# Adding b2 on VectorE and scaling by gates on ScalarE in a mixture-of-experts block

**Profile.** How to read it: one execution, slowest core, us unless ns; L and a number is a source line. 1 busy time by engine, 2 the same in 40 slices (tenths; PEclk the granted TensorE clock), 3 DMA queues, 4 the chain that set the end, 5 groups by cost and what they waited for, 6 DMA issues and landing times.

```text
span 702.1 us, 25589 instructions
## 1 busy us (share of the span) xinstructions
PE 555.6 (79%) x9812; PEld 461.5 (66%) x9828; DVE 535.8 (76%) x1576; ACT 331.0 (47%) x821; POOL 401.0 (57%) x667
## 2 busy tenths in 40 slices
PE   2676899999926988888888888888866989999900
PEld 2445689999924766666667766666754879888800
DVE  6899777777725788899878999878864887777734
ACT  1232344554504556666666666645633545455400
POOL 3477777840127355777777777664553667665610
PEclk9986899999967899999999999999977999999965
DMA  7621364332211000111101101110001254333166
GB/s 217 182 62 50 107 179 124 90 90 87 77 37 32 18 18 18 33 34 33 33 25 31 33 28 33 33 30 14 16 17 51 75 141 116 93 81 90 58 180 191
DMA packets 65946, 50.12 MB, mean 71 GB/s; under 512 B 7996, under 2 KB 59452, under 8 KB 65830
## 3 DMA queue, kind: packets, MB, share of 16 engines
q1 hardware_dynamic: 57190, 30.70, 16.1%
q0 software_dynamic: 8640, 17.78, 7.9%
HBM read 25.28 MB, written 23.15 MB: 69 GB/s over the span
## 4 chain that ended last, share of the span: by engine, by line
PE 49%; DVE 29%; issue 6%; POOL 5%; ACT 4%; DMA 3%; SPq 3%; POOLq 0%; DVEq 0%; ACTq 0%
PE psum L1622 7%; PE psum L1722 5%; PE psum L1762 5%; DVE w1f L1073 5%; PE psum L1724 5%; PE psum L1723 5%; PE psum L1763 5%; PE psum L1761 5%; DVE krow L1103 3%; DVE qrow L1103 2%; PE psum L1711 2%; ACT w1f L819 2%; PE psum L1592 2%; DMA xn<-result_rows 2%; PE psum L1568 1%
## 5 line engine op out<-in xcount | busy, mean ns | idle before, releaser
L1351 DVE SCALAR_TENSOR_TENSOR rl<-psum,rh 128x512 f16<-128x512 f32 x156 | 104.6, 690 | 39.4 <-ACT rh L910 39.4
L1762 PE MATMUL psum<-w2l,rh 128*128 x624 | 115.7, 219 | 0.1
L1763 PE MATMUL psum<-w2h,rl 128*128 x624 | 115.7, 219 | 0.0
L1761 PE MATMUL psum<-w2h,rh 128*128 x624 | 113.1, 219 | 0.0
L910 ACT ACTIVATE rh<-psum 128x512 f16<-128x512 f32 x156 | 93.2, 597 | 40.1 <-PE psum L1724 35.4
L717 POOL DMA_INDIRECT result_rows<-ysb,y_row x78 | 74.8, 959 | 46.1 <-DVE ysb L1370 31.5
L1722 PE MATMUL psum<-gh,w1h 128*128 128x256 f16 x312 | 86.9, 279 | 5.7 <-DVE gl L1346 3.5
L1723 PE MATMUL psum<-gl,w1h 128*128 128x256 f16 x312 | 86.4, 277 | 0.0
L1724 PE MATMUL psum<-gh,w1l 128*128 128x256 f16 x312 | 86.4, 277 | 0.0
L670 POOL DMA_INDIRECT xn<-expert_rows,y_at_i x64 | 62.5, 977 | 31.4 <-DMA expert_rows<-ysb 16.4
L659 POOL DMA_INDIRECT first_rows<-xn,slot_i x64 | 62.8, 981 | 28.7 <-issue 18.9
(11 more groups left out here) (271 smaller groups left out, 1353.8 us busy)
## 6 DMA issues: line engine op xcount, KB each, us to landing
xg<-dispatch_rows SPq DMA_DIRECT2D x39, 130.0 KB
xg<-first_rows SPq DMA_DIRECT2D x39, 128.0 KB
expert_rows<-ysb SPq DMA_DIRECT2D x39, 128.0 KB
xn<-result_rows SPq DMA_DIRECT2D x32, 128.0 KB, 2.8
xres<-in_L_attn_x_dram SPq DMA_DIRECT2D x4, 512.0 KB, 6.2
w1f<-in_L_ffn_W_dram SPq DMA_DIRECT2D x1, 2048.0 KB, 9.2
out_dram<-xres SPq DMA_DIRECT2D x4, 512.0 KB, 3.5
result_rows<-ysb,y_row POOLq DMA_INDIRECT x78
```

Source lines behind the costliest of these rows:

```text
L1351: nc.vector.scalar_tensor_tensor(out=rl[:, u, 2 * h:2 * h + 2, :].rearrange("p j s -> p (j s)"), in0=z[2 * u + h], scalar=0.0, in1=rh[:, u ...
L1761: nc.tensor.matmul(o, rh[:, u, j, a], wh, start=False, stop=False)
L1762: nc.tensor.matmul(o, rh[:, u, j, a], wl, start=False, stop=False)
L1763: last = nc.tensor.matmul(o, rl[:, u, j, a], wh, start=False, stop=(j == HC - 1))
```

**Starting point.**

| what | us or share |
|---|---|
| median time | 700.75 |
| profiled execution: its time, its span | 703.83, 702.1 |
| TensorE, VectorE, ScalarE busy over the span | 79%, 76%, 47% |
| TensorE busy in 556 to 665 us and 80 to 198 us (the expert stages) | 106.69 of 109, 115.00 of 118 |
| second expert stage: starts of emptying, first and last tile (39 tiles) | 544.3, 665.9 |
| VectorE's wait for TensorE before a tile's emptying, second stage | about 0.18 to 0.24 |
| end, 671 to 702 us: DMA engines busy, rate | 0.73, 203 GB/s |

**Computes.**

```python
x = x + 0.5 * moe(layernorm(x), Wr, br, W1, b1, W2, b2)
x = x + attention(layernorm(x), Wq, Wk, Wv, Wo)
x = x + 0.5 * moe(layernorm(x), Wr, br, W1, b1, W2, b2)

def moe(x, Wr, br, W1, b1, W2, b2):
    ...
    logits = xt @ Wr + br
    top_vals, top_idx = jax.lax.top_k(logits, TOP_K)
    ...
    gate = jax.nn.softmax(sparse_logits, axis=-1)
    h = jax.nn.relu(jnp.einsum('td,edh->teh', xt, W1) + b1)
    y = jnp.einsum('teh,ehd->ted', h, W2) + b2
    out = jnp.einsum('ted,te->td', y, gate)
```

**Change tried.** VectorE now adds b2, held for all partitions in float32 and already scaled, while it empties a tile's PSUM; it reads the tile's expert number into a register for this. The two bias matmuls of a tile go. In the second mixture ScalarE multiplies the rows in `ysb` by the gates, in place, after that addition. At the end the rows are fetched in five pieces, ten transfers, each into its own place in SBUF, and ScalarE's queue stores five pieces. In the first layer normalisation, groups 2 and 3 of the four groups are normalised by ScalarE.

```diff
+        LAST = ((0, 8), (8, 16), (16, 24), (24, 28), (28, 32))
...
             def fetch_last(m):
-                wait_some(sp, added, B + m - LAST_U + 1 if m >= LAST_U else 0)
+                first, end = LAST[m]
                 for k in range(TOPK):
-                    sp.dma_start(y_last[:, m % LAST_U, k, :, :], ys_v[:, k, m * UT:(m + 1) * UT, :]
-                                 ).then_inc(fetched_last[m % LAST_U], 16)
+                    sp.dma_start(last_rows(m)[:, k, :, :], ys_v[:, k, first:end, :]).then_inc(fetched_last[m], 16)
...
+            def first_norm(m):
+
+                act.wait_ge(scales_done, 1)
+                for t in range(W[0]):
+                    c = m * W[0] + t
+                    last = nc.scalar.activation(row_of(0, m, 0, t)[:, 0:D - 1], xres[:, c, 0:D - 1], ACT.Identity,
+                                                bias=less_mean[:, c:c + 1], scale=rstd[:, c:c + 1])
+                last.then_inc(ln_done, 1)
...
+            def weigh_rows(t):
+
+                act.wait_ge(y_added, t + 1)
+                for h in range(SH):
+                    rows = ysb[:, t % YB, h, :]
+                    last = nc.scalar.activation(rows, rows, ACT.Copy, scale=meta[:, t, h, 1:2])
+                last.then_inc(y_done, 1)
+
             def last_batch(t, u):
...
                         relu(ffn, t + 1, 1 - u)
                     if ffn == 1:
                         last_batch(t, u)
+                        weigh_rows(t)
...
             expert_tiles(1)
+            for m, (first, end) in enumerate(LAST):
+                act.wait_ge(added, B + m + 1)
+                act.dma_start(out_v[:, first:end, :], xres[:, first:end, :]).then_inc(out_stored, 16)
...
             def result(ffn, t, u):
+
+                if t in PHASES[ffn] or t == 0:
+                    dve.wait_ge(table_done, tables_by(ffn, PHASES[ffn].index(t) + 1 if t else 0))
+                e = nc.values_load_multi_w_load_instructions(
+                    tab_e[0:1, t:t + 1], engines=(mybir.EngineType.DVE,), min_val=0, max_val=E - 1)[1][0]
+                bias = b2f[:, bass.ds(e, 1), :].broadcast_to([P, SH, D])
+                if ffn == 0:
+                    a, done = u, y_done
+                    wait_some(dve, rows_stored[u], (t - u) * 8)
+                else:
+                    a, done = t % YB, y_added
+                    wait_some(dve, stored[a], (t // YB) * 32)
+                    if t < PHASES[1][0]:
+                        nc.vector.tensor_copy(y_row[:, a, :], meta[:, t, :, 0])
+                    else:
+                        nc.vector.tensor_scalar(y_row[:, a, :], meta[:, t, :, 0], t_off[:, t:t + 1], None, ALU.add)
                 dve.wait_ge(y_full, ffn * TILES + t + 1)
...
-                for h in range(SH):
-                    last = nc.vector.tensor_scalar(ysb[:, a, h, :], y[u][:, h * D:(h + 1) * D],
-                                                   meta[:, t, h, 1:2], None, ALU.mult)
-                last.then_inc(y_done, 1)
+                nc.vector.tensor_tensor(ysb[:, a, :, :], y[u][:, 0:SH * D].rearrange("p (h d) -> p h d", d=D), bias,
+                                        ALU.add).then_inc(done, 1)
...
+            def add_last(m):
+
+                first, end = LAST[m]
+                xr, rows = xres[:, first:end, :], last_rows(m)
+                dve.wait_ge(fetched_last[m], 16 * TOPK)
+                nc.vector.tensor_tensor(xr, xr, rows[:, 0, :, :], ALU.add).then_inc(add_chain, 1)
+                dve.wait_ge(add_chain, B + m + 1)
+                nc.vector.tensor_tensor(xr, xr, rows[:, 1, :, :], ALU.add).then_inc(added, 1)
...
-            for m in range(1, UNITS[0]):
-                first_norm(m)
+            dve.wait_ge(ln_chain, 2 * LN_LINKS)
+            nc.vector.scalar_tensor_tensor(out=less_mean[:, rest], in0=mean[:, rest], scalar=-1.0, in1=rstd[:, rest],
+                                           op0=ALU.mult, op1=ALU.mult).then_inc(scales_done, 1)
+            first_norm(1)
...
                 for h in range(SH):
                     o = y[u][:, h * D:(h + 1) * D]
-                    nc.tensor.matmul(o, w1s_all[:, :], bias, start=True, stop=False)
                     for j in range(HC):
...
-                        nc.tensor.matmul(o, rh[:, u, j, a], wh, start=False, stop=False)
+                        nc.tensor.matmul(o, rh[:, u, j, a], wh, start=(j == 0), stop=False)
```

More of the change, by code:

```diff
@@ L76, in macaron_kernel @@
         wr, wr_last = sb("wr", [P, E]), sb("wr_last", [P, E])
-        w1s_all = sb("w1s_all", [P, P], F16)
-        b2hl = sb("b2hl", [P, E, D], F16)
-        neg_row = sb("neg_row", [2, 1])
+        b2f = sb("b2f", [P, E, D])
         ident = sb("ident", [P, P])
@@ L96, in macaron_kernel @@
         stats = sb("stats", [P, NT, 6])
-        mean, dif, rstd, var, half, newton = (sb(n, [P, NT]) for n in ("mean", "dif", "rstd", "var", "half", "newton"))
+        mean, dif, rstd, var, half, newton, less_mean = (
+            sb(n, [P, NT]) for n in ("mean", "dif", "rstd", "var", "half", "newton", "less_mean"))
         guess = sb("guess", [P, NT], I32)
@@ L138, in macaron_kernel, with last_rows @@
         rh, rl = sb("rh", [P, 2, HC, SLOT_T], F16), sb("rl", [P, 2, HC, SLOT_T], F16)
-        LAST_U = RING * W[0] * TOPK * DW // (TOPK * UT * D)
-        y_last = xn[:, :, :, :].rearrange("p n k c -> p (n k c)")[:, 0:LAST_U * TOPK * UT * D].rearrange(
-            "p (u k t d) -> p u k t d", u=LAST_U, k=TOPK, t=UT)
+        LAST = ((0, 8), (8, 16), (16, 24), (24, 28), (28, 32))
+        LAST_ROW = TOPK * D
+        XN_HOLDS = RING * W[0] * TOPK * DW // LAST_ROW // 8 * 8
+        xn_flat = xn[:, :, :, :].rearrange("p n k c -> p (n k c)")
+        def last_rows(m):
+            first, end = LAST[m]
+            flat, at = (xn_flat, first) if end <= XN_HOLDS else (w1f_flat, first - XN_HOLDS)
+            return flat[:, at * LAST_ROW:(at + end - first) * LAST_ROW].rearrange("p (k t d) -> p k t d", k=TOPK, d=D)
         ysb = sb("ysb", [P, YB, SH, D])
-        b2f = sb("b2f", [2, E, D])
         YG = 4
@@ L196, in macaron_kernel @@
         picked = prob[:, 0:TOPK * NT * E // (2 * QB), :].rearrange("p n (t e) -> p (n t) e", e=E)
-        b2r = rh[0:2, 0, :, :].rearrange("p j (k d) -> p (j k) d", d=D)
         o_sb = sb("o_sb", [P, MT_AT + NM])
@@ L238, in macaron_kernel @@
         scattered = [sem(f"scattered{u}") for u in range(2)]
-        b2_chain = sem("b2_chain")
+        b2_loaded, y_added = sem("b2_loaded"), sem("y_added")
+        scales_done = sem("scales_done")
         table_chain, table_done, padded = sem("table_chain"), sem("table_done"), sem("padded")
@@ L248, in macaron_kernel @@
             sem(n) for n in ("stats_done", "aggr_done", "root_chain", "rstd_done"))
-        fetched_last = [sem(f"fetched_last{u}") for u in range(LAST_U)]
+        fetched_last = [sem(f"fetched_last{m}") for m in range(len(LAST))]
         out_stored = sem("out_stored")
@@ L278, in macaron_kernel @@
         N_WEIGHT_LOADS = 4
-        N_CONSTS, N_MORE = 6, 10
+        N_CONSTS, N_MORE = 6, 8
         taken_reset, ends_done = sem("taken_reset"), sem("ends_done")
@@ L378, in _ @@
             sp.dma_start(wr_last[0:D - 1, :], Wr[D - 1:D, :].broadcast_to([D - 1, E])).then_inc(router_loaded, 16)
-            sp.dma_start(b2f[:, :, :], b2[None, :, :].broadcast_to([2, E, D])).then_inc(router_loaded, 16)
             sp.dma_start(w1f[:, :, :], W1.rearrange("e d h -> d e h")).then_inc(w1_loaded, 16)
@@ L382, in _ @@
             sp.dma_start(w2f[:, :, :, :], W2.rearrange("e (j p) d -> p e j d", p=P)).then_inc(w2_loaded, 16)
+            sp.dma_start(b2f[:, :, :], b2[None, :, :].broadcast_to([P, E, D])).then_inc(b2_loaded, 16)
             for k, w in enumerate((Wq, Wk, Wv, Wo)):
@@ L451, in _ @@
                 sp.wait_ge(stored[u], 32 * ((TILES + YB - 1 - u) // YB))
[L453 to L458, removed]
+            for m in range(len(LAST)):
                 fetch_last(m)
[L460 to L463, removed]
+            sp.wait_ge(out_stored, 16 * len(LAST))
         @block.gpsimd
@@ L491, in _ @@
             pool.wait_ge(ln_done, 1)
-            for a, v in ((tri_e, 1.0), (b2hl, 0.0), (no_token, 0.0)):
+            for a, v in ((tri_e, 1.0), (no_token, 0.0)):
                 nc.gpsimd.memset(a[:], v).then_inc(filled, 1)
-            nc.gpsimd.iota(neg_row[:, :], [[0, 1]], base=0, channel_multiplier=-1,
-                           allow_small_or_imprecise_dtypes=True).then_inc(more_consts, 1)
             nc.gpsimd.iota(row_at[:, :], [[SLOT_T, TILES]], base=0, channel_multiplier=0,
@@ L501, in _ @@
             nc.gpsimd.memset(expert_step[:, 1:E], 1.0).then_inc(more_consts, 1)
-            nc.gpsimd.memset(w1s_all[:, :], W1SCALE).then_inc(more_consts, 1)
             nc.gpsimd.iota(tag[:, :, :, 0], [[B * S, TOPK], [P, NT]], base=0, channel_multiplier=1,
@@ L505, in _ @@
             nc.gpsimd.iota(row_no[:, :], [[0, 1]], base=0, channel_multiplier=1).then_inc(more_consts, 1)
```

(59 more changed lines are left out.)

**Outcome.** Slower: a run takes 0.84% more time than it did.

The changed kernel takes 706.23 us against 700.41 us for the kernel before in the same runs (16 each): a ratio of 1.0084, interval 1.0063 to 1.0104, so 5.8 us more. The forecast was 708.

A forecast was written before the change was run, and what follows sets the result against it. TensorE, busy about 98%, was taken to set the pace in both expert stages, with a ScalarE-VectorE loop taking over in the second after the change. 700.75 - 4.2 - 2 - 6 + 20 = 708.5 us; predicted 708, range 695 to 720.

The forecast's parts named there:

- this loop: Second expert stage: ScalarE and VectorE wait on each other in a closed loop, 3.65 us a tile against 3.20, 20 us more.
- The forecast's sum: Second expert stage, one turn: scalings 0.8, rounding 0.3, two relus 1.1, second residual 0.7, addition 0.42, hand-offs 0.2, in all 3.5 us.
- the register read: Second expert stage, VectorE: reading the expert's index into a register, 0.30 plus some 0.2 us, hides partly behind the residual.
- The scalings: Second expert stage, ScalarE: two scalings of a tile by its gates take 0.8 us of the turn.
- taking two bias matmuls of 0.055 us from each tile: First expert stage, TensorE: 0.11 us a tile saved, 4.2 us over 39 tiles.
- less work on VectorE: Start: sixteen of 24 normalisations leave VectorE, some 4.1 of 6.2 us; with waiting for router logits, 2 us counted as gained.
- the end gains 6 us: End: fetches no longer wait for additions, so 6.3 MB take 23 us plus landing instead of 31, about 6 us less.
- The forecast's other branch, without a loop: Second expert stage: if scalings overlap so the loop closes in TensorE's 3.0 us, it gains 4 us; kernel near 686 us.

**Why the prediction was right, and where its terms were off.**

The changed kernel is 5.8 us slower, and the main cause is the second expert stage. It went from 121.6 to 131.4 us because scaling by the gates on ScalarE closed a loop with VectorE: ScalarE scales tile t, rounds tile t+3 and takes the relu of tile t+2; VectorE forms that relu's residuals and only then adds b2 to tile t+1; ScalarE waits for this sum before it scales tile t+1. The end of the kernel gave 7.5 us of this back. One turn took 3.30 to 3.36 us in the steady tiles, 3.36 us on average, and TensorE, which had set the pace with 3.17 us on average, fell idle. These 28 steady turns lost 5.3 us; another 4.5 us were lost in the first eight turns of the stage (32.8 instead of 28.3 us). With the same instructions but each scaling one tile later in ScalarE's order, the steady turns fell to 3.12 us, the first eight to 29.3 us and the stage to 121.1 us, and the kernel to 0.9887 of the time before, from 1.0084.

Point by point:

- That this loop would cost more than everything else gains was forecast, and it held. Its size was off: 3.65 us a tile was forecast, 0.45 to 0.55 us more than before and 20 us in all (0.45 us would make 17.6). The mean over the stage was 131.4 / 38 = 3.46 us, 0.26 us more and 9.8 us in all, and a steady turn took 3.30 to 3.36 us. The starts of one turn give its terms: scalings 0.60 us until the next instruction, row tags and rounding 0.35, first relu 0.63, the two residuals 1.20, row numbers 0.07, addition and hand-off 0.45, in all 3.30 us. The forecast's sum was 3.52 us, led through both relus and one residual instead of one relu and both residuals (1.8 us either way), and then 0.13 us was put on it for the register read. So two terms were mis-sized. The scalings were taken at 0.8 us, from an activation with two per-partition operands (486 ns each); with the scale alone they take 394 ns each and 0.69 us for the pair, and the next instruction starts 0.60 us after the first began. The Trainium skill (ScalarE: Activation LUTs, What ACT_TABLE_LOAD costs) gives 186 ns plus 0.833 ns an element for an activation with immediate operands and about 93 ns more for each per-partition operand; an estimate from that page for 128 elements is 386 ns with one such operand and 479 ns with two, and the trace agrees with 394 and 486 ns. The register read on VectorE costs nothing in nearly every tile, as it hides behind the residuals (the row numbers start 1.20 us behind the first residual, that is two residuals of 0.60 us, with no wait between).
- That taking two bias matmuls of 0.055 us from each tile saves 4.2 us in the first expert stage was wrong. The stage went from 118.1 to 118.4 us. The false step was to read TensorE's 98% busy share as "its matmuls set the pace" and so to count their time as saved in full: the engine's own issue stood only 0.04 us a tile behind them. With the bias matmuls removed from the kernel before and nothing else done, a steady tile of the first stage fell by 0.04 us of the 0.11, the kernel's time didn't move (0.9989, 0.9958 to 1.0019), and TensorE's waits for its own issue grew from 0.6 to 2.3 us in 70 us. With the expert's number no longer read on TensorE, these waits vanished and a steady tile of the changed kernel fell from 3.035 to 2.875 us.
- That less work on VectorE saves 2 us at the start was half right. VectorE does reach the first tile's rounding residual 1.75 us sooner (70.73 instead of 72.48 us), but tile 1's rows arrive no sooner: the transposes that need them start at 71.76 us against 71.62 before, and TensorE waits 2.40 us for them instead of 0.73. GpSimd scatters the rows at a fixed pace, a new scatter each 1.26 us; its first one starts at 26.43 us against 25.69, and nothing in the change speeds it up. TensorE's granted clock then rises from 1.2 to 2.4 GHz at 78.1 us instead of 76.8, and the first tile is emptied at 80.2 us instead of 79.4. Whether the longer wait delays the clock isn't shown: in the changed kernel with the expert's number not read on TensorE this wait was 2.50 us and the clock rose at 77.0 us, in the kernel before with the new end alone it was 1.11 us and the clock rose at 77.9 us. In three traces with the new start the first tile was emptied at 79.5 to 80.2 us, in three with the old one at 79.1 to 80.1: no gain.
- That the end gains 6 us, because fetches no longer wait for additions, was right in kind and a little low. It took 28.7 us instead of 36.2, and the new end put alone into the kernel before gave a ratio of 0.9865 (0.9799 to 0.9931) with an end of 28.3 us. Rows are fetched into places of their own and stored from another queue, so nothing in SyncE's queue waits for an addition; the pieces are also larger, and what each of these won isn't told apart. The Trainium skill (Trainium Kernel Development and Optimization, Key Constraints) says that transfers issued from several queues run on the same 16 DMA engines, so that several queues save issue time alone. The trace agrees as far as the engines' share goes, which with two queues is 1.01 at 274 GB/s; no run here has a further queue.

The errors cancelled in part: 10 us too much for the loop, against 4 us of gain that didn't come in the first stage and 2 us at the start. That the forecast of 708 us lies near 706 is in part luck; that the loop would outweigh the gains is not. (The forecast's other branch, without a loop, adds up to 684.6 us and not 686.) In the two traces the stretches sum to +3.4 us without the attention; the other 2.4 us of the measured 5.8 aren't found in these single traces and stay open (the interval reaches from 4.4 to 7.3 us). With the scaling one tile later the changed kernel stands at 0.9887 of the time before, and the new end put alone into the kernel before gives 0.9865: nothing that these runs resolve is left over for the removed matmuls or the new start.

**What to carry to other kernels.**

When work moves to an engine that looks half idle, write down each engine's order of instructions for a tile and follow the waits around: if engine A waits for B's newest result and B's next result needs A's work behind that wait, the tile time can't be less than the sum around the loop (here 3.30 us), whatever the busy shares say. Letting the moved work lag one tile opened this loop at no cost in instructions (131.4 us fell to 121.1). And before counting removed matmuls as saved, look at whether gaps before the weight loads are put down to issue, that is to nothing that the profile shows: here they were small before (0.6 us in 70 us), but they grew to 2.3 us once the matmuls were gone, and the engine's instruction stream was the limit.

**What the runs showed that was not expected.**

- TensorE can look 99.8% busy (69.83 of 70 us in 120 to 190 us of the changed kernel) and still be paced by its instruction stream: the profile books 219 ns for each of its matmuls with W2, though they start about 0.055 us apart, so they overlap, and only the waits of the weight loads for issue, 2.2 us against 0.6 before, show it. Dropping the read of the expert's number and the addresses computed from it was worth 0.16 us a tile, more than two matmuls of 0.055 us each.
- A register read on VectorE (`tab_e`, 0.30 us in its queue) cost next to nothing behind two running instructions of 0.69 us each.
- A scaling on ScalarE with one per-partition operand takes 394 ns for 128x128, with scale and bias 486 ns.
